# Weight copies issued by a count of transfers under way, 118 in place of 104

**Profiler page.** The page is one execution under the profiler, slowest core; times in us unless marked ns, Lnnn a source line. Parts: engine busy times, 40 slices in busy tenths (PEclk is TensorE's granted clock), DMA queues, the critical chain, the costliest instruction groups (busy, mean ns, idle before and its releaser), DMA issues.

```text
span 2453.6 us, 32862 instructions; the slowest of 8 cores (2430.4 to 2453.6 us)
## 1 busy us (share of the span) xinstructions
PE 1866.5 (76%) x11058; PEld 1085.1 (44%) x11058; DVE 1306.8 (53%) x1832; ACT 1025.5 (42%) x1304; POOL 236.6 (10%) x329
## 2 busy tenths in 40 slices
PE   2889888989888898966994398667677776768680
PEld 1434344343434343422442276445555555545460
DVE  4578888888788888877775432122212222222117
ACT  2487778788777878765231011000000000001014
POOL 0000000000000000010000021101111111111110
PEclk9999999999999999988996599889888888888895
DMA  9799989697978887799878589999999999999957
GB/s 252 132 111 113 112 106 118 95 118 97 119 96 111 105 112 103 95 154 111 133 146 140 94 193 238 236 216 230 226 226 230 227 227 224 227 221 229 228 112 277
DMA packets 60449, 401.28 MB, mean 164 GB/s; under 512 B 10560, under 2 KB 10848, under 8 KB 31360
## 3 DMA queue, kind: packets, MB, share of 16 engines
q0 software_dynamic: 31712, 243.70, 69.7%
q1 hardware_dynamic: 28576, 155.48, 19.7%
HBM read 579.64 MB, written 146.93 MB: 296 GB/s over the span
## 4 chain that ended last, share of the span: by engine, by line
PE 32%; DMA 23%; DVEq 17%; DVE 17%; issue 6%; ACT 2%; POOL 2%; ACTq 0%; SPq 0%; another core or an unknown queue 0%; POOLq 0%
DMA s_wg<-d_wgt,s_idw 21%; PE pS L1308 10%; DVEq L730 9%; DVEq L768 6%; DVE s_acc L731 4%; PE pY L1327 4%; PE pO L509 3%; PE pS L475 2%; DVE s_e L769 2%; PE pM L556 2%; PE pS L858 2%; PE pO L535 2%; DVE s_o L744 2%; DVE s_ot L777 1%; ACT s_ln L667 1%
## 5 line engine op out<-in xcount | busy, mean ns | idle before, releaser
L624 ACT ACTIVATE s_e<-pS,s_bias 128x1024 bf16<-128x1024 f32 x512 | 566.7, 1114 | 153.1 <-PE pS L475 148.3
L1308 PE MATMUL pS<-s_xgT,s_ring 128*128 128x256 bf16 x4096 | 487.7, 279 | 10.7 <-DMA s_ring<-w 7.2
L1308 PEld LDWEIGHTS pS<-s_xgT,s_ring 128*128 128x128 bf16 x4096 | 409.4, 100 | 86.1 <-issue 12.9
L1338 ACT ACTIVATE s_gs<-pS 128x512 bf16<-128x512 f32 x128 | 76.4, 597 | 806.0 <-PE pS L1308 772.7
L535 PE MATMUL pO<-s_e,s_v 128*128 128x512 bf16 x1024 | 290.2, 388 | 47.2 <-DVE s_e L769 46.6
L731 DVE TENSOR_TENSOR s_acc<-s_acc,s_e 128x1024 f32<-128x1024 f32 x256 | 313.7, 1226 | 22.5 <-ACT s_e L624 1.3
L475 PE MATMUL pS<-s_q,s_k 128*128 128x512 bf16 x1024 | 310.0, 385 | 8.2 <-ACT s_e L624 6.5
L1371 DVE TENSOR_TENSOR s_h<-pS,s_gs 128x512 bf16<-128x512 f32 x128 | 88.6, 692 | 415.9 <-PE pS L1308 376.7
L1327 PE MATMUL pY<-s_ring,s_h 128*128 128x512 bf16 x1024 | 245.1, 383 | 11.6 <-DVE s_y L1358 11.6
L556 PE MATMUL pM<-s_xnT,s_w 128*128 128x512 bf16 x896 | 243.4, 379 | 12.6 <-DVE s_cmax L786 10.4
L1290 PE MATMUL pSb<-s_identb,s_xg 128*128 128x128 bf16 x256 | 28.2, 298 | 236.5 <-DMA s_wg<-d_wgt,s_idw 236.5
(11 more groups left out here) (201 smaller groups left out, 1863.6 us busy)
## 6 DMA issues: line engine op xcount, KB each, us to landing
d_cpy<-w POOLq DMA_DIRECT2D x104, 1024.0 KB, 14.2
s_ring<-d_cpy SPq DMA_DIRECT2D x104, 1024.0 KB, 24.3
s_ring<-w POOLq DMA_DIRECT2D x88, 1024.0 KB, 34.5
s_xs<-x SPq DMA_DIRECT2D x16, 512.0 KB, 19.7
d_acc<-s_zero SPq DMA_DIRECT2D x8, 1024.0 KB, 34.6
s_xr<-x SPq DMA_DIRECT2D x16, 512.0 KB, 14.1
s_fa<-d_acc SPq DMA_DIRECT2D x16, 512.0 KB, 6.5
out<-s_fo SPq DMA_DIRECT2D x16, 512.0 KB, 4.0
```

Of the source, the lines that this page charges most:

```text
L624: s.activation(s_e[:, (n % NE) * 1024:(n % NE + 1) * 1024], pS[n % 2][:], AF.Exp, bias=s_bias[h % 2][:], scale=SCALING).then_inc(ex, 1)
L1308: mm = t.matmul(pS[i % 2][:, m * 512 + u * 256:m * 512 + (u + 1) * 256], w[:, (f0 + u) * 1024 + j * 128:(f0 + u) * 1024 + (j + 1) * 128], ...
```

**Starting point.**

| What | Value |
|---|---|
| Time, median of 3 runs | 2454.45 us (2450.84 to 2476.55) |
| Profiled execution: its time, span of its slowest core | 2455.19 us, 2453.6 us |
| TensorE busy | 1866.5 us, 76% |
| VectorE busy | 1306.8 us, 53% |
| ScalarE busy | 1025.5 us, 42% |
| GpSimd busy | 236.6 us, 10% |
| DMA, mean over the span | 164 GB/s, 401.28 MB |
| First and last issue of a copy | 51.0 us, 1259.9 us |
| First and last read of a copy | 1417.2 us, 2343.6 us |

**Task.**

```python
x = x + layernorm(attn(layernorm(x)))
x = x + layernorm(ffn(layernorm(x)))
# attn: A = softmax(Q1 K1^T / sqrt(128)) - lam * softmax(Q2 K2^T / sqrt(128)); O = A V
#       O = O / rms(O) * rms_scale * (1 - LAMBDA_INIT); O @ Wo
# ffn:  probs = softmax over tokens of silu(h @ router_w1) @ router_w2
#       wts, idx = top_k(probs, 256); xin = h[idx]
#       y = (silu(xin @ w1) * (xin @ w2)) @ w3; out[idx] += y * wts / sum(wts)
```

**Patch.** The count of copies rises from 104 to 118, with three in the prologue, 107 in attention and eight in the output projection. In attention and in the output projection the waits for `exp` steps and for tiles are taken out; each copy from the fourth on waits for the copy three before it to have landed, by four semaphores used in turn. The prologue's waits stay. Which of the blocks are copied follows from the count by `is_copy`, so that 74 blocks are still cast on the way into the ring.

```diff
-NCOPY = 104
-PRO_COPY, WO_COPY = 2, 6
+NCOPY = 118
+PRO_COPY, WO_COPY = 3, 8
...
-    cp_st = sem("cp_st"); ...
+    cp_st = [sem(f"cp_st{i}") for i in range(4)]; ...
...
-            for k in range(3):
-                g.wait_ge(ex, 16 * B + 1 + 5 * k)
-                copy_cast(g, PRO_COPY + 3 * B + k)
+            for k in range(4 if B % 3 == 0 else 3):
+                copy_cast(g, PRO_COPY + 3 * B + (B + 2) // 3 + k)
 
     def copy_cast(g, n):
+        if n >= 3:
+            g.wait_ge(cp_st[(n - 3) % 4], 16 * ((n - 3) // 4 + 1))
         i = COPIES[n]
-        g.dma_start(d_cpy.ap()[n], wmat[i % 3].ap()[i // 3]).then_inc(cp_st, 16)
+        g.dma_start(d_cpy.ap()[n], wmat[i % 3].ap()[i // 3]).then_inc(cp_st[n % 4], 16)
...
         for k in range(WO_COPY):
-            g.wait_ge(wo_mm, 1 + 2 * k)
             copy_cast(g, NCOPY - WO_COPY + k)
...
                 if i == COPIES[0]:
-                    y.wait_ge(cp_st, 16 * NCOPY)
+                    for m in range(4):
+                        y.wait_ge(cp_st[m], 16 * ((NCOPY - 1 - m) // 4 + 1))
```

More of the change, by code:

```diff
@@ L229, in build_program @@
     rln_s = sem("rln_s"); rex_s = sem("rex_s"); ot_v = sem("ot_v")
-    cp_st = sem("cp_st"); wo_ld = sem("wo_ld"); wo_mm = sem("wo_mm"); rw_ld = sem("rw_ld")
+    cp_st = [sem(f"cp_st{i}") for i in range(4)]; wo_ld = sem("wo_ld"); wo_mm = sem("wo_mm"); rw_ld = sem("rw_ld")
     bt_ld = sem("bt_ld"); xr_ld = [sem(f"xr_ld{i}") for i in range(7)]; q_var = sem("q_var"); q_rstd = sem("q_rstd")
```

**Outcome.** Run time went up by 1.8%.

The change made the kernel slower: 2509.66 us (median of 4 runs, 2501.13 to 2511.68) against 2465.5 us (median of 4, 2450.84 to 2516.22) in the runs of the kernel before that were taken with it, a ratio of 1.0178 with a 95% interval of 1.0099 to 1.0257. Later sets of the kernel before had medians of 2451.47 us (17 runs) and 2451.11 us (13 runs). Some runs, that of 2516.22 us among them, are up to 3% slower, mostly with a lower granted clock on some cores; the ratios leave them out, and the last row of the table of stages leaves out four cores at 0.79.

What follows compares the result with a forecast made beforehand. DMA was taken to bound the experts' weight stream, from about 1420 to 2330 us, and to bound it still after the change. From 2454 us, 57 us saved and 5 us for late loads gave 2402 us, range 2382 to 2432 us.

Steps and rivals of the forecast that it cites:

- The gain: In the experts, 14 casting loads become plain loads of bfloat16 copies, each saving 4.1 us: 57 us less.
- The price of a cast load: In the weight stream of the experts: 7.0 us per MB of the software queue, 7.4 us per 1.05 MB matrix.
- The check that 77 cast loads and 104 plain ones fill 910 us: In the experts' weight stream: 570 + 340 = 910 us, the length of the stretch from about 1420 to 2330 us.
- The step that failed: Before 1300 us: DMA shares of 0.76 and 0.69 leave room for most of 104 us of added copies; 5 us allowed.
- the price of a copy: Before 1300 us: 14 more casting copies cost 104 us of DMA, at 7.4 us per cast matrix.
- the room: DMA shares of 0.76 from 850 to 1040 us and 0.69 from 1200 to 1300 us leave space for most added copies.
- 5 us allowed: Allowance added to the forecast time for loads that come late because of the moved copies: 5 us.
- 22 us of copies ahead: In attention, three copies under way precede each next-head weight load by about 22 us; it has about 40 us until needed.
- The worst case given: Copies crowd the heads' and output projection's weight loads, some 8 us late at eight places; the 57 us go back: 2460 us.

Runs made afterwards that it cites:

- the last row of the table of stages: The kernel after with its last eight copies waiting for every second tile of the output projection again: 2468.7 us, ratio 1.0058 to the kernel before.

**Why the prediction was wrong.**

The prediction was 2402 us, in a range of 2382 to 2432 us, with 0.86 for faster; the kernel took 2509.66 us and became slower. The main cause is that the 14 copies that were still to be issued when attention ended ran back to back beside the output projection, whose loads of x and stores of normed rows came late behind them. With these 14 copies left out (and another block's copy read in their place) the projection took 137.9 us in place of 211.6 us, and the kernel 2425.6 us in place of 2509.7 us.

The gain was close to right in size. It was forecast as 57 us less in the experts, by 7.4 us for a cast load and 3.3 us for a plain one. With 118 plain reads but only the old 104 copies, 14 of them read a second time in place of those that are missing, the experts took 51 us less, and the kernel 2415.8 us, 1.3% faster than before. In the kernel as changed they took 37 us less. The three kernels that have 118 plain reads and the new rule took 925 to 931 us there, the two with fixed steps 915 to 917 us; why is open.

That 57 us came so near was in part luck. The price of a cast load was the mean over copies into DRAM and loads into the ring, which differ. In the experts of the kernel before, from 1420 to 2300 us, the two queues read (packets, MB, share):

```profile
q0 software_dynamic: 17382, 96.60, 64.1%
q1 hardware_dynamic: 14127, 102.93, 36.4%
```

That is 0.641 x 880 / 96.60 = 5.8 us per MB for the software queue, gathers and scatters counted in, or 6.1 us for a block, and again 3.3 us for a plain one. By these prices fourteen exchanges would give 40 us and not 57; the measured 51 us lie between. The check that 77 cast loads and 104 plain ones fill 910 us left out the gathers and scatters, about 20 of the 96.60 MB, so it could not confirm 7.4 us.

The step that failed is the next one: that the 14 more copies, 104 us of DMA, fit into time that a DMA share of 0.76 late in attention and 0.69 in the projection leaves free, so that 5 us cover what comes late. In place of 5 us the experts started 92 us later, 19 us of it from attention and 74 us from the projection. Three errors lie in the step.

The first is the price of a copy. It was set at 7.4 us, from the mean of the whole software queue and from one full stretch, 1040 to 1130 us. Of the 12.7 MB in that stretch, the eight loads of the output projection's weights (4.2 MB) and four loads of x (2.1 MB) end in SBUF, and GB/s count only the destination. A copy reads 2.1 MB and writes 1.05 MB back to DRAM. With DMA full from 500 to 1000 us in the kernel after, the software queue, which carries copies and the heads' weight loads there, reads so (packets, MB, share; first after, then before):

```profile
q0 software_dynamic: 3990, 55.74, 99.9%
```

```profile
q0 software_dynamic: 3672, 53.46, 84.3%
```

That is 0.999 x 500 / 55.74 = 9.0 us per MB after, or 9.4 us for a copy of 1.05 MB (weight loads counted at the same price), and GpSimd issued one about every 10 us. Before, at a share of 84%, it was 7.9 us per MB. The 14 more copies thus ask for about 132 us and not 104.

The second is the room. The busy share of DMA isn't proportional to what is moved: before, the share from 850 to 1040 us was 0.76 at 101 GB/s; after, it was 1.00 at 111 GB/s. A sum by the price with DMA full shows what was left. A head of attention took 133 us before, from one issue of its keys' weights to the next. Its 12 copies and three weight loads are 14.2 MB, at 9.0 us per MB 127 us of DMA. With the change it has 13.4 copies, 15.6 MB, 140 us. Over eight heads, as an estimate, the stream thus falls some 54 us behind, which is about six copies (the later end of attention and the loads of the projection's weights, which work against each other, are left out). The trace shows six that were not yet issued when attention ended, at 1171.7 us, and 139 us from head to head. The page before had a weak hint that was not used: a copy took 14.2 us to land while one was issued about every 11 us.

Third, only the heads' weight loads were looked at as victims, with 5 us allowed. They did come late: TensorE waited 24 us on the slowest core for keys' weights in attention, a wait that was not there before, and attention ended 19 us later. The prediction put 22 us of copies ahead of such a load. From 500 to 1000 us a load of keys' weights took 31 us to land in place of 16 us, and it was issued later as well, because GpSimd issues these loads in order behind the copies' waits. But the larger victims were the x loads and the stores of the projection: their stage grew by 74 us. An x load took 50.7 us to land in place of 14.1 us, and VectorE waited 46 us for x and 33 us for stores. The worst case given, 2460 us from late weight loads, named the right kind of harm on the wrong loads and at about two thirds of its size: 57 us, where the experts started 92 us late.

Which part of the change did it? The count alone, at fixed steps, left the time where it was (1.0016, interval 0.9990 to 1.0042): the experts gave 53 us and started 41 us late. The rule alone, with 104 copies, cost 1.05% (1.0059 to 1.0152). Together they cost 1.78%: the rule lets left-over copies go back to back where the steps had spread them. With only the projection's steps put back the kernel came down from 2509.7 to 2468.7 us. Fixed steps tie the copies to the progress of the work whose loads they would displace; whether that tie helps, or only the wider spacing, was not tested apart.

That the extra write to DRAM is why a copy costs more was not tested by itself. As an estimate, from 500 to 1000 us after, the copies' 50.5 MB stand for 151 MB read and written, and the heads' weights for 10.5 MB read, in all 324 GB/s for one core. By the Trainium skill, page HBM Reference, section Specifications (TRN2), about 358 GB/s are each core's effective share of the memory when both cores of a pair are streaming. The estimate comes within a tenth of that figure, which fits a limit in the memory; no run here tells it from a limit in the DMA engines. The three prices, estimates as well, fit it too: a copy, a cast load and a plain load read and write 3.15, 2.1 and 1.05 MB of memory in 9.4, 6.1 and 3.3 us, which is 2.9 to 3.1 us per MB of memory traffic each time.

**What to carry to other kernels.**

Before work is moved into a stage that looks free, price it with that stage's own transfers at full DMA, and compare the sum with the stage's length; here the busy share of DMA promised room for a third more, and a tenth more was moved. Look for every other load and store in the stage and in the one behind it: a copy that lands late costs nothing by itself while nobody reads it yet, but what queues beside it, or is issued behind it, may be on the path. Here a limit on the number under way kept copies going beside the projection, and waits on the progress of the projection, put back for its copies, were worth 41 us.

**What the runs showed of the hardware.**

The DMA engines showed a busy share of 0.76 at 101 GB/s and 1.00 at 111 GB/s in the same stretch with the same kinds of transfers. A copy with a cast of one block into DRAM cost 9.4 us with DMA full, a cast load into SBUF 6.1 us and a plain load 3.3 us in the experts (gathers and scatters counted in with the cast loads). The experts with 104 plain reads took 955 us in the two kernels with the new rule, where they started later by 20 and 67 us, against 968 us before; this was not followed up.
